# Feed-forward with the weights stationary, small blocks in the inverse, sums of squares on ScalarE, and a new order of the attention steps

### What is the reference?

```python
x = x + 0.5 * F(layernorm(x))
x = x + A(layernorm(x))
x = x + 0.5 * F(layernorm(x))

# F: 16 experts of inner width 176, top 4 of 16, and a shared expert of width 352
g = einsum('th,ehi->tei', x, w_gate); u = einsum('th,ehi->tei', x, w_up)
a = silu(g) * u * combine[:, :, None]          # combine: the router's weights, 0 for 12 of 16
y = einsum('tei,eih->th', a, w_down) + (silu(x @ sw_gate) * (x @ sw_up)) @ sw_down

# A, for each of 16 heads of 128: q, k, v = silu(conv4(x @ W.T)); e = v_hat - v, v_hat = k @ Wsv.T
# sums over the head's width of e*e, |e|, v_hat*v_hat, v*v, v_hat*v, k*k, q*q; a small MLP of three
# of these gives beta and the decay g; then over the tokens
S = S * exp(g)[..., None]
S = S + k[..., None] * ((v - k @ S) * beta)[..., None, :]
o = (q * scale) @ S
# then a norm, a sigmoid gate and the output projection Wo
```

### What was edited?

- Feed-forward: a chunk of 128 columns of the gate and up weights is stationary and 512 tokens stream past it (50 steps of a chunk and a half of the tokens in place of 144 of an expert and a block). The products lie with the inner width on the partitions and go to the down projection without a transpose. The combine weights are transposed once, written to memory, and read back as rows copied to all partitions of a tile `ct`; VectorE multiplies by them in an instruction of its own.
- The small transfers of the MLP's weights are issued by SyncE and not by ScalarE; GpSimd's first layernorm step comes ahead of its semaphore increments and of clearing `inv`.
- Inverse: at half-block widths 32 and 64 the matmuls work on the diagonal blocks alone (more of them at width 32), from `AM`, which ScalarE now writes.
- The sums of e*e, v_hat*v_hat and v*v come from ScalarE's accumulation, in 8 pieces each, and no longer from VectorE's reduction, which keeps v_hat*v.
- The order of the attention's steps on every engine is another (some 1,900 lines of the diff, not shown: the same calls in another sequence).

```diff
-        STEPS = [(g, n, e) for g, (_, ne) in enumerate(GROUPS) for n in range(TB) for e in range(ne)]
+        PARTS = ((0, SHARED), (SHARED, 14), (14, CHUNKS))
+        STEPS = [(c, b) for lo, hi in PARTS for b in range(B) for c in range(lo, hi)]
+        NS, ROUTED = len(STEPS), len(STEPS) - SHARED * B
+        TURN = 7
+        LOADS = ((0, 3), (3, 7), (7, 14), (14, CHUNKS))
...
+        def experts_of(c):
+            g, at = (c - SHARED) // 11, (c - SHARED) % 11 * P
+            return [(g * E // 2 + e, max(0, e * INTER - at), min(P, (e + 1) * INTER - at))
+                    for e in range(at // INTER, (at + P - 1) // INTER + 1)]
+        def pair_of(s):
+            return 2 * ((s + (s >= TURN)) % 2)
...
+            for c in range(BN):
+                for m, (w, bias) in enumerate((("Wb1", "bb1"), ("Wa1", "ba1"))):
+                    at = (2 * (c % 2) + m) * MLP
+                    sy.dma_start(w1[4 * c:4 * c + 3, c // 2, at:at + MLP], a[w]).then_inc(s_const, 16)
...
+        def ffn_loads(sy, r):
+            lo, hi = LOADS[r]
+            gu, wd, at = (gu2, wd2, 14) if lo >= 14 else (gu01, wd01, 0)
+            sy.dma_start(gu[:, lo - at:hi - at, :, :, :], a["w_gu"][:, lo:hi]).then_inc(s_fw[r], 16)
+            sy.dma_start(wd[:, lo - at:hi - at, :], a["w_dn"][:, lo:hi]).then_inc(s_fw[r], 16)
+        def ffn_rows(sy, f):
+            if f:
+                sy.wait_ge(f_cm, ROUTED)
+            sy.wait_ge(ct_sb, 2 * (f + 1))
+            sy.dma_start(ct_scr, combT).then_inc(s_scr, 16)
+            sy.wait_ge(s_scr, 16 * (2 * f + 1))
+            for s in range(SHARED * B, NS):
+                c, b = STEPS[s]
+                k = s - SHARED * B
+                if k >= 4:
+                    sy.wait_ge(f_cm, f * ROUTED + k - 3)
+                for e, lo, hi in experts_of(c):
+                    sy.dma_start(ct[lo:hi, k % 4, :], ct_scr[e:e + 1, b * WIDE:(b + 1) * WIDE].to_broadcast([hi - lo, WIDE]))\
+                        .then_inc(s_cb[k % 4], 16)
...
-                for k in range(KB):
-                    t = te.matmul(bank[i % 2][:, 0:2 * INTER], xT[:, k, n * P:(n + 1) * P], weights_of(g, e)[:, k, :],
-                                  start=(k == 0), stop=(k == KB - 1))
...
+            def free(slot):
+                if slot < 2:
+                    if f:
+                        te.wait_ge(x_up, 6 + 2 * slot)
+                elif slot - 2 == TURN:
+                    te.wait_ge(ct_sb, 2 * (f + 1))
+                else:
+                    te.wait_ge(f_act, f * NS + slot - 1 - (slot - 2 > TURN))
+            def up(s):
+                c, b = STEPS[s]
+                w = width(c)
+                for r, (lo, hi) in enumerate(LOADS):
+                    if c == lo and b == 0:
+                        te.wait_ge(s_fw[r], (f + 1) * 32)
+                if c == 0:
+                    te.wait_ge(ln_xT, 8 * f + 2 * b + 2)
+                free(s + (s >= TURN))
+                for j, done in ((0, f_gu), (1, f_up)):
+                    for k in range(KB):
+                        t = te.matmul(bank[pair_of(s) + j][0:w, :], gu_of(c)[:, k, j, 0:w], xT[:, k, b * WIDE:(b + 1) * WIDE],
+                                      start=(k == 0), stop=(k == KB - 1))
+                    t.then_inc(done, 1)
+            def turn_rows():
+                te.wait_ge(router, (f + 1) * ROUTER)
+                free(TURN)
+                for n in range(TB):
+                    t = te.transpose(bank[2 * (TURN % 2) + n // 4][0:E, n % 4 * P:(n % 4 + 1) * P], comb[:, n, :], ident[:, :])
                 t.then_inc(f_gu, 1)
-            def turn(t):
-                g, n, c, hi, i = TURNS[t]
-                te.wait_ge(f_act, f * PAIRS + i + 1)
-                if t >= 2:
-                    te.wait_ge(f_trs, f * NT + t - 1)
-                elif f:
-                    te.wait_ge(x_up, 7 + t)
-                for k, w in chunks(c, hi):
-                    m = te.transpose(bank[2 + t % 2][0:w, k * P:(k + 1) * P],
-                                     act[:, (TB * g + n) % 2, (c + k) * P:(c + k) * P + w], ident[:, :])
-                m.then_inc(f_tr, 1)
...
+            def down(s):
+                c, b = STEPS[s]
+                w = width(c)
+                if c == 0:
+                    for q in (2 * b, 2 * b + 1):
+                        te.wait_ge(lg_rows, 4 * f + q + 1)
+                        te.matmul(bank[4 + q], zeros[:, :], xT[:, 0, b * WIDE:(b + 1) * WIDE], start=True, stop=False,
+                                  skip_group_check=True)
+                if c < SHARED:
+                    te.wait_ge(f_act, f * NS + s + 1)
+                else:
+                    te.wait_ge(f_cm, f * ROUTED + s - SHARED * B + 1)
+                for j in range(4):
+                    n = 4 * b + j
+                    m = te.matmul(bank[4 + n // 2][:, n % 2 * H:(n % 2 + 1) * H], hr[0:w, s % 4, j * P:(j + 1) * P],
+                                  wd_of(c)[0:w, :], start=False, stop=(c == CHUNKS - 1), skip_group_check=True)
                 m.then_inc(f_dn, 1)
...
+            for s in range(NS):
+                if s == TURN:
+                    turn_rows()
+                up(s)
+                if s == 0:
+                    layernorm_te(te, 2 * f, 2)
+                    layernorm_te(te, 2 * f, 3)
+                if s == 1:
+                    logits_of(2)
+                    logits_of(3)
+                if s >= 2:
+                    down(s - 2)
...
-            for c in range(BN):
-                for m, (w, bias) in enumerate((("Wb1", "bb1"), ("Wa1", "ba1"))):
-                    at = (2 * (c % 2) + m) * MLP
-                    se.dma_start(w1[4 * c:4 * c + 3, c // 2, at:at + MLP], a[w]).then_inc(s_w1, 16)
...
+            def silu_of(s):
+                w = width(STEPS[s][0])
+                se.wait_ge(f_gu, f * (NS + 1) + s + (s >= TURN) + 1)
+                if s >= 2:
+                    se.wait_ge(f_act, f * NS + s - 1)
+                se.activation(sg[0:w, s % 2, :], bank[pair_of(s)][0:w, :], ACT.Silu).then_inc(f_sg, 1)
...
-            def act_of(i):
-                g, n, e = STEPS[i]
-                at = GROUPS[g][0] + e
-                u = TB * g + n
-                if g == 1 and n == 0 and e == 0:
-                    ve.wait_ge(router, done + ROUTER)
-                if e == 0 and u >= 2:
-                    ve.wait_ge(f_tr, f * NT + ends[(u - 2) // TB, (u - 2) % TB])
-                ve.wait_ge(f_sg, f * PAIRS + i + 1)
-                ve.scalar_tensor_tensor(act[:, u % 2, e * INTER:(e + 1) * INTER], bank[i % 2][:, INTER:2 * INTER],
-                                        comb[:, n, at:at + 1], sg[:, i % 2, :], ALU.mult, ALU.mult).then_inc(f_act, 1)
+            def act_of(s):
+                w = width(STEPS[s][0])
+                ve.wait_ge(f_sg, f * NS + s + 1)
+                ve.wait_ge(f_up, f * NS + s + 1)
+                if s >= 4:
+                    ve.wait_ge(f_dn, f * NS + s - 3)
+                ve.tensor_tensor(hr[0:w, s % 4, :], bank[pair_of(s) + 1][0:w, :], sg[0:w, s % 2, :], ALU.mult).then_inc(f_act, 1)
+            def weigh(s):
+                k = s - SHARED * B
+                ve.wait_ge(s_cb[k % 4], 16 * rows_loaded(f, k))
+                ve.wait_ge(f_act, f * NS + s + 1)
+                ve.tensor_tensor(hr[:, s % 4, :], hr[:, s % 4, :], ct[:, k % 4, :], ALU.mult).then_inc(f_cm, 1)
...
+            ge.wait_ge(s_early, 16 * 3)
+            layernorm_ge(ge, 0)
             for s in every:
                 ge.sem_inc(s.sem, LEAD * s.per)
-            ge.memset(inv[:, :], 0.0).then_inc(inv_zero, 1)
-            ge.wait_ge(s_early, 16 * 3)
-            layernorm_ge(ge, 0)
-            ge.wait_ge(f_dn, ends[1, TB - 1])
+            ge.memset(inv[:, :], 0.0).then_inc(att_zero, 1)
+            ge.wait_ge(f_dn, SHARED * B + 11 * B)
             ge.memset(back[:, 0:4096], 0.0).then_inc(att_zero, 1)
...
+            def blocks(l, c):
+                s = 1 << l
+                return [(2 * m * s, (2 * m + 1) * s, 2 * (m + 1) * s, c * HALF + m * s) for m in range(HALF >> l)]
             @live
             def i_tx(h, b, l):
...
                     te.wait_ge(*trs[1].of(h, l - LOW))
                 for n in range(NC):
                     c = b * NC + n
-                    left = pairs(Tm[:, c:c + 1, :], l)[:, 0, :, 0, :]
-                    m = te.matmul(I[:, c * HALF:(c + 1) * HALF].rearrange("p (m r) -> p m r", r=1 << l),
-                                  Mb[:, l % 2, b, n, :], left, start=True, stop=True)
+                    if l == LOW:
+                        left = pairs(Tm[:, c:c + 1, :], l)[:, 0, :, 0, :]
+                        m = te.matmul(I[:, c * HALF:(c + 1) * HALF].rearrange("p (m r) -> p m r", r=1 << l),
+                                      Mb[:, b, n, :], left, start=True, stop=True)
+                    else:
+                        for lo, mid, hi, at in blocks(l, c):
```

(210 more changed lines are left out.)

1777 lines of the change are left out of this document (959 added, 818 removed).

### Where does the old version spend its time?

The page is one execution under the profiler, slowest core; times in us unless marked ns, Lnnn a source line. Parts: engine busy times, 40 slices in busy tenths (PEclk is TensorE's granted clock), DMA queues, the critical chain, the costliest instruction groups (busy, mean ns, idle before and its releaser), DMA issues. The chain is left out here.

```text
span 1836.0 us, 27565 instructions
## 1 busy us (share of the span) xinstructions
PE 1646.3 (90%) x9552; PEld 1309.8 (71%) x9552; DVE 1066.1 (58%) x1828; ACT 841.4 (46%) x2095; POOL 514.0 (28%) x802
## 2 busy tenths in 40 slices
PE   6999998557789989988988988998998899999999
PEld 4777776236678777877877877877787777777776
DVE  2322223347879878888887887888887312322222
ACT  2222222244555755765665665575664321322222
POOL 1000000011453454455355345345536300000000
PEclk9999999767999999999999999999999999999999
DMA  8000000000120120121121012112113235000000
GB/s 297 1 1 1 1 1 0 9 1 14 35 58 14 41 61 14 48 61 31 47 57 40 25 47 62 34 27 63 32 54 122 52 127 214 1 1 1 0 7 18
DMA packets 122041, 78.81 MB, mean 43 GB/s; under 512 B 56304, under 2 KB 110384, under 8 KB 121136
## 3 DMA queue, kind: packets, MB, share of 16 engines
q1 hardware_dynamic: 120864, 77.03, 14.0%
q10 hardware_dynamic: 1040, 0.02, 0.0%
HBM read 56.58 MB, written 20.46 MB: 42 GB/s over the span
## 5 line engine op out<-in xcount | busy, mean ns | idle before, releaser
L600 DVE SCALAR_TENSOR_TENSOR front<-proj,comb,front 128x176 f32<-128x176 f32 x288 | 115.3, 400 | 434.0 <-ACT front L444 434.0
L1070 PE MATMUL bank<-KQ,front 128*128 128x128 f32 x1792 | 250.9, 293 | 67.8 <-issue 42.5
L1070 PEld LDWEIGHTS bank<-KQ,front 128*128 128x128 f32 x1792 | 230.7, 204 | 79.7 <-issue 61.7
L444 ACT ACTIVATE front<-proj 128x176 f32<-128x176 f32 x288 | 91.5, 318 | 346.1 <-PE proj L355 345.9
L355 PE MATMUL proj<-back,xT 128*128 128x352 f32 x640 | 218.9, 465 | 4.5 <-ACT xT L436 2.8
L2262 DVE SCALAR_TENSOR_TENSOR front<-proj,pall,front 128x1022 f32<-128x1022 f32 x144 | 183.5, 1275 | 33.2 <-ACT front L1663 14.4
L959 PE MATMUL proj<-xT,wqkv 128*128 128x512 f32 x384 | 185.5, 628 | 19.3 <-DVE front L2262 15.9
L2889 POOL TENSOR_TENSOR front<-front 128x512 f32<-128x512 f32 (+6 forms) x112 | 57.6, 514 | 465.5 <-PE bank L1070 259.4
L355 PE MATMUL proj<-front,xT 128*128 128x352 f32 x512 | 172.6, 459 | 0.0
L2416 DVE TENSOR_TENSOR KQ<-KQ,front 128x1024 f32<-128x1024 f32 x112 | 152.3, 1360 | 10.1 <-PE bank L1070 8.3
L355 PEld LDWEIGHTS proj<-back,xT 128*128 128x128 f32 x640 | 114.7, 192 | 42.9 <-issue 5.4
(11 more groups left out here) (201 smaller groups left out, 3150.7 us busy)
## 6 DMA issues: line engine op xcount, KB each, us to landing
m_img<-back SPq DMA_DIRECT2D x16, 512.0 KB, 3.2
inv<-t_img SPq DMA_DIRECT2D x16, 512.0 KB, 4.2
back<-t_img SPq DMA_DIRECT2D x16, 512.0 KB, 5.0
o_scr<-obuf SPq DMA_DIRECT2D x15, 512.0 KB, 3.9
back<-in_w_gu SPq DMA_DIRECT2D x20, 352.0 KB, 9.4
wqkv<-in_wqkv SPq DMA_DIRECT2D x16, 384.0 KB, 4.7
front<-in_w_gu SPq DMA_DIRECT2D x16, 352.0 KB, 12.5
front<-o_scr SPq DMA_DIRECT2D x11, 512.0 KB, 6.9
```

The lines of the kernel that those rows point to most:

```text
L444: se.activation(sg[:, i % 2, :], bank[i % 2][:, 0:INTER], ACT.Silu).then_inc(f_sg, 1)
L600: ve.scalar_tensor_tensor(act[:, u % 2, e * INTER:(e + 1) * INTER], bank[i % 2][:, INTER:2 * INTER], comb[:, n, at:at + 1], sg[:, i % 2, : ...
L1070: m = te.matmul(dst, suf[:, c * P:(c + 1) * P], right, start=True, stop=True)
```

### How fast was the old version?

| quantity | value |
|---|---|
| time, median of 3 runs | 1844.44 us (1840.13 to 1847.72) |
| time of the profiled execution | 1837.77 us, span 1836.0 us |
| granted TensorE clock, mean | 0.959 of full speed |
| busy share of the span | TensorE 90%, weight load 71%, VectorE 58%, ScalarE 46%, GpSimd 28% |
| first feed-forward: first matmul of the up projection starts | 18.07 us |
| start of the kernel: last of ScalarE's 41 transfer issues starts; its first table load | 15.53 us; 16.05 us |
| start of the kernel: GpSimd's clearing of `inv`; its first step of the layernorm | 8.99 us, 3.51 us long; 12.54 us |
| attention, 700 to 960 us (four heads): 16 matmuls with 64x128 weights in the last level (L1131) | start at 772.55 us, the next group at 773.63 us |
| attention, same stretch: masked copies L2437 | 24, mean 436 ns |
| attention, same stretch: `proj` to ScalarE in one piece of 128x1024 | mean 1047 ns |

### Faster or slower?

New time over old: 0.9701, so faster.

The changed kernel takes 1787.19 us (median of 4 runs, 1784.69 to 1788.75) against 1842.29 us: a ratio of 0.9701, 95% interval 0.9672 to 0.9730. The forecast was 1772 us, range 1722 to 1812. The profiled execution took 1788.75 us, its span is 1786.9 us, 49 us less than that of the profiled execution before. (The table divides these two spans. The medians lie 55 us apart; the profiled execution of the kernel before, at 1837.77 us, was one of its shorter ones.)

A forecast was written before the change was run, and what follows sets the result against it. The prediction took TensorE to bound both feed-forward and attention. From 1844 us it subtracted 42 for the feed-forward, 6 for the start and 24 for the attention, giving 1772 us, range 1722 to 1812.

The forecast's parts named there:

- TensorE bounds the feed-forward, and 200 transposes of it go, 22 us each time less 1 us: Feed-forward: TensorE busy all 100 us of a stretch; without 200 transposes 22 us leave each, less 1 us, 42 us in all.
- VectorE's extra multiply: Feed-forward: VectorE's added multiply was to fit, as its 100 us hold 21 us of work.
- The start is 6 us earlier: Start of the kernel: first projection matmul, at 18 us before, to start some 6 us earlier, bounded by the weights' arrival.
- The attention gives 24 us: Attention: 1.5 us a head from shorter TensorE work, fewer waits and the new order, 24 us in all.
- TensorE bounds the attention: Attention: TensorE sets the pace, busy 235 of 260 us for four heads, with VectorE at 219 and ScalarE at 161.
- The small blocks: Inverse in the attention: the last level on small blocks should save 0.7 us of TensorE a head.
- half-block width 32: Inverse in the attention: at this width twice as many small matmuls roughly break even.
- VectorE loses 3.2 us of its reduction and 1.7 us of masked copies a head: Attention, per head: VectorE loses about 3.2 us of its 4.4 us reduction and four masked copies of 1.7 us.
- ScalarE's pieces cost 9 us a head and hold `proj` 3 us longer: Attention, per head: ScalarE's 24 pieces, 12.4 us for three passes of 1.05, add 9 us; `proj` is held 3 us longer.
- the recurrence's copies and the release of `proj`: Attention, slower case: ScalarE's pieces delay these, 5 of 9 us landing on each head's period, 1876 us; chance of slower 0.08.

### Why the forecast of 1772 us was right in its main part and 15 us too low

The main cause of the measured 55 us is the feed-forward: with the attention of before put back on every engine the kernel took 1792.6 us, 50.7 us under its before, and the changed kernel 1787.2 us. (The 50.7 us include the earlier start.) All of the changes in the attention together are worth about 5 us.

**TensorE bounds the feed-forward, and 200 transposes of it go, 22 us each time less 1 us: held.** The first became 27.1 us shorter and the second 21.4, TensorE busy all 100 us of a middle stretch both times. VectorE's extra multiply did fit: 26 us of work in 100 us. Why the first won 5.7 us more than the second was not tried; before, it did begin slowly, with four matmuls of 352 columns in 2.48 us at 18.07 us, against 1.26 us at the beginning of the second.

**The start is 6 us earlier: half missed, +4 us.** ScalarE's transfer issues and GpSimd's clearing did leave the path, and the first transposes of the layernorm start at 9.2 us and not 14.2. But the first step now needs half of the tokens where it needed one block, and sixteen matmuls for the router's logits stand ahead of it (3.60 us there, where sixteen of them took 1.85 us at 24.95 us); it starts at 15.8 us against 18.1. The same need costs 5.2 us that were not forecast ahead of the second feed-forward: from the last output projection to the first up projection there are 9.0 us in place of 3.8.

**The attention gives 24 us: this is the step that failed, 9.6 us by the traces.** Its parts:

- *"TensorE bounds the attention", by 235 of 260 us busy.* Not by itself. Adding up for each kind of matmul the usual distance between two starts gives 218 us of work before and 208 after, in about four heads of 65 us; busy time counts more, as a group of matmuls is shown busy for longer than the distance to the next start (0.44 against 0.37 us). The small blocks saved more of TensorE than forecast: 2.2 to 2.5 us a head, where 0.7 was put down. For half-block width 32 the forecast was that twice as many small matmuls break even; sixteen of them cost 0.37 to 0.5 us, against 1.7 to 1.8 us for sixteen on full tiles. The period of a head fell only from 66.3 to 64.9 us.
- *VectorE loses 3.2 us of its reduction and 1.7 us of masked copies a head.* Both went. But its busy time per head went only from 55.6 to 55.1 us (545.1 us of 650 in 9.8 heads, 551.9 in 10.0). Taking what each instruction lasted beyond the shortest of its kind, some 2.5 us a head before and 6 after were time in which VectorE stood behind GpSimd. That such waiting costs the changed kernel time is shown: with three of GpSimd's passes per head cut to 16 columns the kernel took 1747.6 us and the period was 61.4 us; with these passes replaced by fills of about the same length, which read nothing, it took 1752.7 us. So about 35 us of the 1787 hang on GpSimd's reading of SBUF in these three passes, up to 13 of them (an estimate) by way of TensorE's clock, whose mean grant rose from 0.97 to 0.99 with it. What the same fills would win in the kernel before was not run, so how much of the missing 14 us the added 3.5 us of standing a head explain stays open.
- *ScalarE's pieces cost 9 us a head and hold `proj` 3 us longer.* Mis-sized: the instruction and the read of its accumulator overlap, so that a piece from `proj` costs 0.25 us by its starts and not 0.29 + 0.22, and eight hold `proj` 2.1 us in place of 1.05. ScalarE's busy time rose by 5 us a head (400.4 to 458.3 us of 650). That was still no gain: in the old order the sums on ScalarE made the kernel slower, from 1786.7 to 1807.7 us. By the traces the time goes where a copy by ScalarE, on which TensorE's next transpose in the inverse waits, ends later, behind eight of the pieces: 17.4 us of waiting in ten heads against 0.2. The forecast named the recurrence's copies and the release of `proj` as what the pieces could delay; it was this copy.
- *The new order helps a little.* With everything else kept, the old order took 1807.7 us, so the new one is worth 20.5 us, about what the move of the sums had cost. It does not fit the old sums: with these put back on VectorE the new order took 1913.4 us, VectorE waiting 6.6 us a head for a square. Behind the middle heads time is lost: from the start of the third head from the end to the output projection there are 296.7 us in place of 279.9, and the output projection took 100.3 us in place of 96.4, with a granted clock of 0.91 in it in place of 1.00.

The small blocks with the old order and the old sums took 1786.7 us: the same time as the whole change, without the new order and without the move of the sums.

The Trainium skill, on the page "SBUF — State Buffer", section "Who interferes with whom", has the rule that bears on this: VectorE and GpSimd share a pair of ports under an exclusive lock, and a VectorE instruction with two inputs in SBUF is held up by a GpSimd instruction that reads SBUF, not by one that only writes. The trace agrees: the multiply on KQ took 2.92 us when it began 0.07 us behind GpSimd's multiply of `ot`, and 1.21 us when it began 0.01 us behind a fill of the same tile. Instructions that read one tile were held up in these traces as well, beside a reading pass and beside a fill: an in-place addition on 8 columns took 0.79 us beside the first and 0.40 us beside the second, each time ending 0.02 to 0.03 us after GpSimd's instruction, where 0.16 us is its shortest.

### What carries over to other kernels?

An order made from durations measured in the old order assumes that they stay: look in the new trace for instructions of one shape whose mean has grown, and set them beside the other engine's timeline, as 0.16 us multiplies that last 1 us tell more than any busy share. Ask of work moved off an engine what the place where it lands makes others wait for, and time each part of a joint change alone: here the move of the sums (21.0 us slower) and the new order (20.5 us faster) cancelled to within 1 us. A kernel that waits less can also be granted a faster clock, so read the clock of both runs before a gain is put down to one wait. TensorE's share of an attention made of small matmuls is better read from the distances between starts than from busy time.

### What did the runs show of the hardware?

- Matmuls on small tiles cost less than those on a full tile: 0.37 us for sixteen on 32x32 and 1.07 us for sixteen on 64x64, against 1.73 us for sixteen with 128x128 weights and 64 columns. The last step of the inverse had cost 1.08 us with 128x64 weights and cost 1.07 on 64x64, so halving the partitions that a product sums over saved nothing there. The Trainium skill, page "TensorEngine Tiling (Array Packing)", section "Tiling Modes", says that different tiles load and multiply in parallel. The trace fits it: the blocks of width 32 lie in turn on two sets of partitions and start every 0.02 us, those of width 64 lie all on the same and start every 0.07 us. No run has small blocks of one size on one tile and on several, so that the parallel work is what makes them cheap is not shown.
- A VectorE instruction on 8 columns (0.16 us) lasted 0.8 to 1.6 us when it began while GpSimd was reading, and ended with it.
- With GpSimd writing only, VectorE's multiplies of two tiles kept their 0.16 and 1.21 us, while an in-place addition on 8 columns still ended with a fill (0.34 to 0.71 us).
- ScalarE's accumulating pieces of 128 columns come every 0.25 us, though the profile shows 0.27 us for one and 0.20 us for the read of its accumulator: the two overlap.
- The granted TensorE clock was 0.97 over 650 us of the changed kernel's attention and 0.99 in both kernels in which VectorE waited less for GpSimd.
